# ScalarE scales U and the outputs of graphs 0 to 5, and all engines get new orders

## The edit

`act_support` makes U for tails 0 and 1 (graphs 0 to 5) on ScalarE from `scales` = rstd x DINV, which VectorE computes in one small instruction; `act_norm2` makes their outputs on ScalarE as rstd x R2 + `shifts`. VectorE keeps both for graphs 6 and 7. The order of calls changes on TensorE, ScalarE and VectorE, and slightly on GpSimd, and the PSUM places follow. TensorE gets five idle bf16 matmuls of 512 columns after `spread(0)`. The verdict moves behind the last outputs, and the last two stores are those of graph 7 and graph 6, in place of those of graphs 4 and 5 and of graph 7.

```diff
 TAIL_GRAPHS = [(0, 1, 2, 3), (4, 5), (6,), (7,)]
 TAILS = len(TAIL_GRAPHS)
-STORES = [0, 2, 1, 3]
+STORES = [0, 1, 3, 2]
...
+SCALED = (0, 1)
 TAIL_DVE = ["stats1", "moments1", "U", "stats2", "moments2", "norm2"]
 TAIL_ACT = ["log", "root1", "rstd1", "root2", "rstd2"]
+SCALED_DVE = ["stats1", "moments1", "scales", "stats2", "moments2", "shifts"]
+SCALED_ACT = ["log", "root1", "rstd1", "U", "root2", "rstd2", "norm2"]
...
+        def done(t, name):
+
+            on_act = name in (SCALED_ACT if t in SCALED else TAIL_ACT)
+            steps = (SCALED_ACT if on_act else SCALED_DVE) if t in SCALED else (TAIL_ACT if on_act else TAIL_DVE)
+            return (act_tail if on_act else dve_tail)[t], at(steps, 0, name)
...
             spread(0)
+            idles("X00", 5)
+            lin1(0)
+            turn("direct", 0)
             degrees(0)
-            lin1(0)
+            starts(0)
+            project(0)
+            spread(1)
             degrees(1)
-            project(0)
-            centred()
-            turn("direct", 0)
             project(1)
-            starts(0)
-            spread(1)
-            lin2(0, 1)
             lin2(0, 0)
             lin1(1)
-            folded()
+            lin2(0, 1)
+            starts(1)
+            centred()
             look_up(0, 0, 0)
+            turn("direct", 1)
+            look_up(0, 1, 0)
+            look_up(0, 1, 1)
+            spread(2)
             bd_product()
-            look_up(0, 1, 0)
             messages(0, 0, 0)
-            look_up(0, 1, 1)
...
+            tail_lin1(1)
+            residual(1, 0)
+            lin2(5, 1)
+            tail_lin2(1, 0)
+            lin2(5, 0)
+            tail_out(0)
             messages(0, 1, 3)
             messages(0, 1, 2)
-            lin2(4, 1)
-            messages(4, 0, 1)
+            messages(4, 0, 2)
             messages(4, 0, 3)
-            messages(4, 0, 2)
-            tail_out(0)
-            messages(4, 1, 1)
-            lin2(5, 0)
-            lin2(5, 1)
-            tail_lin1(1)
-            residual(1, 0)
             messages(5, 0, 2)
-            tail_lin2(1, 0)
+            messages(5, 1, 3)
             tail_lin1(2)
+            tail_out(1)
+            tail_lin1(3)
             residual(2, 0)
-            messages(5, 1, 3)
+            residual(3, 0)
             tail_lin2(2, 0)
-            tail_lin1(3)
-            residual(3, 0)
-            tail_out(1)
             tail_lin2(3, 0)
-            count_bad()
             tail_out(2)
             tail_out(3)
+            count_bad()
...
+            def act_support(t):
+                eng.wait_ge(*done(t, "scales"))
+                for j, g in enumerate(TAIL_GRAPHS[t]):
+                    last = eng.activation(U[:, g, :], twin(t, j)[1], ACT.Copy, scale=scales[:, g:g + 1])
+                last.then_inc(act_tail[t], 1)
+
+            def act_norm2(t):
+                eng.wait_ge(*done(t, "shifts"))
+                for g in TAIL_GRAPHS[t]:
+                    last = eng.activation(OUT[:, g, :], R2[:, g, :], ACT.Identity, bias=shifts[:, g:g + 1], scale=rstd[1][:, g:g + 1])
+                last.then_inc(act_tail[t], 1)
 
...
-            negatives(0)
+            squares(0)
+            gauss(0)
+            exp_bias()
             make_choose()
-            squares(0)
-            exp_bias()
-            gauss(0)
-            negatives(1)
-            copy_degrees(0)
             exp1(0, 1)
             lay_b2(0, 0)
-            log1(0, 1)
-            copy_degrees(1)
-            lay_b2(0, 1)
             exp1(0, 0)
             copy_turned("direct", 0)
             log1(0, 0)
+            distance(0, 0)
+            squares(1)
+            copy_features(0)
+            copy_degrees(0)
+            gauss(1)
+            lay_b2(0, 1)
+            distance(0, 1)
...
+            exp1(5, 0)
+            exp1(5, 1)
             exp2(0)
-            squares(5)
+            negatives(0)
             log2(0)
-            gauss(5)
-            exp1(4, 0)
-            lay_b2(4, 1)
-            log1(4, 0)
-            lay_b2(4, 0)
-            exp1(4, 1)
-            exp1(5, 1)
-            log1(4, 1)
-            scale(0, 0)
-            exp1(5, 0)
+            log1(5, 0)
+            copy_y(1)
+            log1(5, 1)
             lay_b2(5, 0)
-            log1(5, 1)
-            log1(5, 0)
             lay_b2(5, 1)
-            copy_y(1)
             exp2(1)
             log2(1)
-            scale(0, 1)
+            scale(0, 0)
+            act_support(0)
+            scale(1, 0)
             copy_y(2)
+            act_support(1)
+            copy_y(3)
             exp2(2)
             log2(2)
-            scale(1, 0)
-            copy_y(3)
             exp2(3)
             log2(3)
+            scale(0, 1)
+            scale(1, 1)
             scale(2, 0)
             scale(3, 0)
+            act_norm2(0)
+            act_norm2(1)
+            scale(3, 1)
             scale(2, 1)
-            scale(1, 1)
-            scale(3, 1)
...
+                if t in SCALED:
+                    eng.tensor_tensor(scales[:, own(t)], rstd[0][:, own(t)], DINV[:, own(t)], ALU.mult).then_inc(dve_tail[t], 1)
+                    return
...
+                if t in SCALED:
+                    eng.wait_ge(*done(t, "U"))
...
+                if t in SCALED:
+                    eng.scalar_tensor_tensor(shifts[:, own(t)], mv[1][:, own(t), 0], -1.0, rstd[1][:, own(t)], ALU.mult, ALU.mult)\
+                       .then_inc(dve_tail[t], 1)
+                    return
...
+            rank(0, "left")
+            split_direct(0, "rest")
+            rank(0, "more")
+            split_direct(0, "mid")
+            counts(0, "found")
+            split_direct(0, "lo")
+            counts(0, "count")
             columns(0, "upper")
...
+            stats_of(1, 0)
             biased(0)
+            message(5, 0)
+            moments_of(1, 0)
             sum2(0)
+            support(1)
             stats_of(0, 1)
-            message(5, 0)
+            biased(1)
             moments_of(0, 1)
-            message(5, 1)
+            sum2(1)
+            stats_of(1, 1)
+            moments_of(1, 1)
+            stats_of(2, 0)
             norm2(0)
-            stats_of(1, 0)
-            moments_of(1, 0)
-            support(1)
-            stats_of(2, 0)
-            biased(1)
             moments_of(2, 0)
-            sum2(1)
+            stats_of(3, 0)
+            moments_of(3, 0)
             support(2)
-            stats_of(3, 0)
+            support(3)
             biased(2)
-            moments_of(3, 0)
-            stats_of(1, 1)
+            biased(3)
             sum2(2)
-            support(3)
+            norm2(1)
+            sum2(3)
             stats_of(2, 1)
-            biased(3)
+            stats_of(3, 1)
+            moments_of(3, 1)
             moments_of(2, 1)
+            norm2(3)
+            norm2(2)
             keep_verdict()
...
-            degree()
             biased_features(0)
             biased_features(1)
             adj_eye(0)
+            degree()
             adj_eye(1)
```

More of the change, by code:

```diff
@@ L185, in gnn_kernel @@
         mv = [sb(f"mv{i}", [P, OWN, 2]) for i in (0, 1)]
+        scales, shifts = sb("scales", [P, OWN]), sb("shifts", [P, OWN])
         root, rstd = ([sb(f"{n}{i}", [P, OWN]) for i in (0, 1)] for n in ("root", "rstd"))
@@ L311, in store @@
         def store(eng, t):
-            eng.wait_ge(dve_tail[t], at(TAIL_DVE, 0, "norm2"))
+            eng.wait_ge(*done(t, "norm2"))
             eng.dma_start(stored(t), of(OUT, t)).then_inc(s_out, 16)
@@ L507, in tail_lin2 @@
                     eng.wait_ge(*taken("wp"))
-                eng.wait_ge(act_tail[t], at(TAIL_ACT, 0, "log"))
+                eng.wait_ge(*done(t, "log"))
                 for j, g in enumerate(pairs(t)[b]):
@@ L517, in tail_out @@
                 eng.wait_ge(s_AI, TAIL_GRAPHS[t][0] // GRAPHS + 1)
-                eng.wait_ge(dve_tail[t], at(TAIL_DVE, 0, "U"))
+                eng.wait_ge(*done(t, "U"))
                 for j, g in enumerate(TAIL_GRAPHS[t]):
@@ L547, in _ @@
+            starts(1)
+            centred()
             look_up(0, 0, 0)
+            turn("direct", 1)
+            look_up(0, 1, 0)
+            look_up(0, 1, 1)
+            spread(2)
             bd_product()
-            look_up(0, 1, 0)
             messages(0, 0, 0)
-            look_up(0, 1, 1)
             look_up(0, 0, 1)
-            turn("direct", 1)
             lin2(1, 0)
[L555 to L559, removed]
@@ L560, in _ @@
-            messages(0, 1, 1)
             look_up(1, 0, 0)
             look_up(1, 1, 0)
+            look_up(1, 1, 1)
+            look_up(1, 0, 1)
             turn("list", 0)
-            messages(1, 1, 0)
+            lin1(2)
             spread(3)
-            look_up(1, 0, 1)
-            lin2(2, 0)
-            look_up(1, 1, 1)
-            lin1(3)
[L570 to L575, removed]
@@ L576, in _ @@
-            turn("list", 1)
```

(236 more changed lines are left out.)

## The program it belongs to

```python
def _L0_gnn_ref(r, e, A, W1, b1, W2, b2, Wa, Wd1, bd1, Wd2, bd2):
    offsets = jnp.linspace(0.0, CUTOFF, NG)
    g = jnp.exp(coeff * (e[:, :, :, None] - offsets) ** 2)
    h = ssp(jnp.einsum('bijg,fg->bijf', g, W1) + b1)      # ssp: softplus - ln 2
    Wf = jnp.einsum('bijf,gf->bijg', h, W2) + b2
    rf = jnp.einsum('bjd,fd->bjf', r, Wa)
    Am = A[:, :, :, None]
    y = jnp.einsum('bjf,bijf->bif', rf, Wf * Am * Am)
    y = ssp(jnp.einsum('bif,df->bid', y, Wd1) + bd1)
    return jnp.einsum('bid,ed->bie', y, Wd2) + bd2

def _L1_gnn_ref(x, adj, weight, bias):
    adj = adj + jnp.eye(N)[None]
    d_inv_sqrt = adj.sum(axis=2) ** (-0.5)
    adj_norm = d_inv_sqrt[:, :, None] * adj * d_inv_sqrt[:, None, :]
    return jnp.einsum('bnm,bme->bne', adj_norm, jnp.einsum('bnd,de->bne', x, weight)) + bias

x = _layernorm(x + _L0_gnn_ref(x, adj, adj, ...))
x = _layernorm(x + _L1_gnn_ref(x, adj, ...))
```

## Where the time went without the edit

| what | value |
| --- | --- |
| time, median of 3 runs | 71.53 us (71.39 to 72.69) |
| the profiled execution, its own time | 71.82 us |
| its span on the slowest core | 70.1 us (cores: 68.4 to 70.1) |
| mean granted TensorE clock of the cores | 0.959 to 0.980 |

### One profiled run, no edit

How to read it: one execution, slowest core, us unless ns; L and a number is a source line. 1 busy time by engine, 2 the same in 40 slices (tenths; PEclk the granted TensorE clock), 3 DMA queues, 4 the chain that set the end, 5 groups by cost and what they waited for, 6 DMA issues and landing times.

```text
span 70.1 us, 1441 instructions; the slowest of 8 cores (68.4 to 70.1 us)
## 1 busy us (share of the span) xinstructions
PE 60.8 (87%) x393; PEld 47.4 (68%) x393; DVE 54.0 (77%) x276; ACT 48.4 (69%) x113; POOL 16.2 (23%) x45
## 2 busy tenths in 40 slices
PE   2939999999999999999999999999999999982000
PEld 1139819885998849794999753858999999641000
DVE  3149999689999999989999970034999975899900
ACT  0727649999999899998980299997982356633600
POOL 6889130780000000000001999500000000020000
PEclk9999999999999999999999999999999999999655
DMA  0959940000000000000000000000000003000040
GB/s 0 185 102 247 278 146 6 0 0 0 0 9 0 0 5 0 0 0 0 9 5 0 0 0 0 0 0 0 0 0 9 0 0 144 6 5 0 17 142 9
DMA packets 2314, 2.32 MB, mean 33 GB/s; under 512 B 248, under 2 KB 1920, under 8 KB 2304
## 3 DMA queue, kind: packets, MB, share of 16 engines
q1 hardware_dynamic: 2144, 2.14, 12.2%
q10 hardware_dynamic: 160, 0.07, 0.3%
HBM read 1.68 MB, written 0.52 MB: 31 GB/s over the span
## 4 chain that ended last, share of the span: by engine, by line
PE 81%; DVE 7%; DMA 5%; issue 1%; ACT 1%
PE bank L463 17%; PE bank L480 16%; PE bank L454 10%; PE bank L403 7%; PE bank L501 5%; DMA diag_rows_sb<-diagonal 5%; PE bank L510 4%; PE bank L390 4%; PE bank L492 3%; PE bank L431 3%; PE bank L373 3%; PE bank L520 2%; DVE R L1098 2%; PE bank L440 1%; DVE OUT L1105 1%
## 5 line engine op out<-in xcount | busy, mean ns | idle before, releaser
L463 PE MATMUL bank<-later_weights,H 128*128 128x128 f32 x96 | 13.0, 282 | 0.0
L463 PEld LDWEIGHTS bank<-later_weights,H 128*128 128x128 f32 x96 | 11.5, 191 | 2.1 <-issue 1.7
L480 PE MATMUL bank<-hot,Z 128*128 128x128 f32 x80 | 10.8, 278 | 0.0
L480 PEld LDWEIGHTS bank<-hot,Z 128*128 128x128 f32 x80 | 9.9, 192 | 0.2
L677 ACT ACTIVATE EX<-bank,first_weights 128x512 f32<-128x512 f32 x12 | 8.2, 689 | 1.5 <-PE bank L454 1.5
L685 ACT ACTIVATE H<-EX,halfc 128x512 f32<-128x512 f32 x12 | 8.6, 722 | 0.0
L1356 POOL TENSOR_SCALAR XTB<-XT,cols 128x512 f32<-128x512 f32 x2 | 3.1, 1578 | 22.8 <-DVE packed_list L911 22.8
L454 PE MATMUL bank<-G,first_weights 64*128 64x512 f32 x24 | 7.7, 724 | 0.0
L1021 DVE TENSOR_SCALAR hot<-OFF,ranks,squareD 128x128 f32<-128x128 f32 x24 | 7.2, 362 | 0.0
L692 ACT ACTIVATE bank<-b_rows 128x512 f32<-128x512 f32 x12 | 7.2, 599 | 0.0
L1038 DVE TENSOR_TENSOR Z<-bank,rows 128x512 f32<-128x512 f32 (+1 forms) x10 | 5.8, 577 | 1.1 <-PE bank L463 1.1
(11 more groups left out here) (153 smaller groups left out, 125.1 us busy)
## 6 DMA issues: line engine op xcount, KB each, us to landing
XT<-x_features SPq DMA_DIRECT2D x2, 256.0 KB, 5.5
A<-adjT SPq DMA_DIRECT2D x2, 128.0 KB, 2.8
A<-adjT SPq DMA_DIRECT2D x1, 256.0 KB, 6.2
out_nodes<-OUT SPq DMA_DIRECT2D x1, 256.0 KB, 2.0
later_weights<-weights SPq DMA_DIRECT2D x1, 192.0 KB, 5.8
later_weights<-w2a SPq DMA_DIRECT2D x1, 128.0 KB, 4.6
out_nodes<-OUT SPq DMA_DIRECT2D x1, 128.0 KB, 1.7
first_weights<-first SPq DMA_DIRECT2D x1, 102.0 KB, 3.9
```

The lines of the kernel that those rows point to most:

```text
L463: last = eng.matmul(bank(stay)[:, bass.ts(p, P)], H[i][:, bass.ts(p, P)], W2T, start=False, stop=p == SLOTS - 1, skip_group_check=True)
L480: last = eng.matmul(bank(stay)[:, bass.ts(g - TAIL_GRAPHS[t][0], P)], Z[u][i][:, p, :], scatter(u, i, p), start=begins, stop=False, skip_g ...
```

## Measured

New time over old: 1.042, so slower.

The change made the kernel slower: 74.39 us median (74.25 to 74.97) against 71.67 us before, a ratio of 1.042 with a 95% interval of 1.036 to 1.048. Medians count all runs, ratios and intervals only those outside a slower state that some executions on eight cores fall into whatever the kernel.

A forecast was written before the change was run, and what follows sets the result against it. The prediction took TensorE to bound the kernel from 4.72 to 61.4 us, with VectorE taking over at the end. Its sum was 71.53 + 0.25 (start) + 0 (middle) - 0.6 (end) = 71.2 us, range 70.0 to 72.5.

The forecast's parts named there:

- the late verdict: End: the verdict comes behind the last outputs and graph 7's store waits for it, about +0.4 us.
- the middle: From 12 to 61 us: VectorE's removed work and ScalarE's new work hide behind TensorE, 0 us, with a risk upwards.
- bring TensorE to its full rate by the first `lin1`: Start: idle matmuls have TensorE at full rate by the first `lin1`, 1.06 us instead of 2.01, giving back 0.95 us.
- `degrees(0)`, done later: Start: idle matmuls fill the wait and `degrees(0)` comes later as added TensorE work, 1.2 us more.
- the start: Start of the kernel: later `degrees(0)` and the full rate by the first `lin1` together, +0.25 us.
- the last stage, up to the last output: End: 1.0 us shorter, through two outputs moved to ScalarE (-0.58 us) and graphs 6 and 7 side by side (-0.4 us).
- Taking two of the last three outputs from VectorE: End: the outputs of graphs 4 and 5 go to ScalarE, off a nearly full VectorE, -0.58 us.
- graphs 6 and 7 side by side: End: both graphs go through the last stage together, another -0.4 us of waiting between engines.
- The slower way that the prediction named: Start and 12 to 18 us: no full rate brought forward (+0.95 us), ScalarE makes TensorE wait another 1 us; about 73.1 us.

## Review

### Why the prediction was wrong

The prediction gave 71.2 us, a small gain; measured were 74.39 us against 71.67.

The main cause of the loss is how TensorE's wait for the first Gaussians was filled. Before, `degrees(0)` filled it. The change put five idle matmuls (their results are never read) there and aimed them at a PSUM bank that still held the edge values. So TensorE stood idle for 0.78 us until ScalarE had read that bank, and on the slowest cores the idle matmuls then took 2.31 us and held the first `lin1` back by 1.63 us; `degrees(0)` had still to be done behind it. With the same five matmuls in a free bank, and nothing else altered, the kernel took 72.72 us, and with `degrees(0)` back in their place it also took 72.72 us: either gives back 1.67 of the 2.72 us, by the medians. The second cause is the late verdict. With `degrees(0)` back and the verdict early as well, two of four runs took 71.35 and 71.71 us, the time of before; the other two took 72.75 and 72.93 us, so by the median (72.23 us) 0.6 us is not accounted for.

Point by point:

- For the middle the prediction counted 0. This held in its result. From the first `lin2` (the first matmul that reads H) to the last `tail_lin2` the slowest core took 47.31 us after and 47.53 before, although the chain of waits moved to ScalarE and VectorE for much of it.
- The prediction had the idle matmuls bring TensorE to its full rate by the first `lin1`, which was to give back 0.95 us. This step failed, and it was the costliest. On the slowest core the `lin1` took 2.08 us as before, and it started 1.63 us after the Gaussians were ready, where the slowest core of before started it 0.25 us after and the sum had no term for a delay. Nothing in the old trace showed the wait for the bank; the new table of PSUM places did, with the edge values (E0) and the output of the first `lin1` (X00) in one bank. The 0.95 us were also there on one core only: before the change the first `lin1` took 2.08 us on the slowest core and 1.13 to 1.19 us on the other seven.
- The prediction put `degrees(0)`, done later, at 1.2 us. On the slowest core the stretch between the first `lin1` and the first `lin2` took 0.65 us more: about 1.0 us for `degrees(0)`, less 0.3 us for a product (`centred`) that moved behind the first `lin2`. In all the start cost 2.25 us, 0.21 us of it a later load, where +0.25 us was forecast.
- The prediction had the last stage, up to the last output, get 1.0 us shorter. This failed too: it took 4.67 us after and 4.65 before. Taking two of the last three outputs from VectorE was to save 0.58 us; the row of outputs on VectorE went from 0.87 us for three to 0.77 us for two, since the second now waited for its rstd. The scaling on ScalarE is a gain all the same: with VectorE scaling again, in the new orders, the last stage took 6.14 us and the kernel 76.14 us at the least. So the new orders cost this stage 1.5 us and the scaling gave it back; the 0.4 us that graphs 6 and 7 side by side were to save does not show.
- The prediction put the late verdict at 0.4 us. That was too small: from the last output to the end of the span took 4.44 us in place of 3.39. The last store of SyncE was issued by 69.99 us, 1.2 us after the last output. Not only the reduction and the cast (until 69.13 us) but also SyncE's reading of the value stands ahead of that store.
- The slower way that the prediction named, that the idle matmuls do not bring the rate forward and ScalarE makes TensorE wait for 1 us, ended at 73.1 us. On the slowest core the first half came true. The second did not: TensorE had no gap between the first `lin1` and the first `lin2` there.

That the cores differ by so much is part of the loss, for the metric is the slowest of eight. After the change the profiled cores spanned 69.7 to 73.2 us, before it 68.4 to 70.1. Before, five of the six cores that started early waited for a load of the adjacency ahead of `degrees(1)` (up to 1.06 us), so that a late start could cost less than itself: core 3 began 1.2 us later than they did and reached its first `lin2` 0.6 us later. With the idle matmuls the length from the end of the first `lin1` to the last `tail_lin2` was 51.9 to 52.1 us on the four cores with slow idle matmuls and 51.9 us on two of the others, so what was lost at the start was kept.

That the rate matters beside the wait is shown by two further runs. With the idle matmuls taken out and nothing in their place, TensorE idled for 1.53 us and the kernel took 74.96 us. Four cores then ran the first `lin1` in 2.08 us; two others ran it in 1.13 us, but right behind it their granted clock fell to 0.50, and one of them took 1.91 us for `project(0)`, which takes 1.05 us at full rate. With nine warm-up matmuls in place of five, so that TensorE was busy until the diagonal came, all eight cores ran the idle matmuls in about 1.25 us and the kernel took 73.18 us. The Trainium skill, on its page "TensorE: Matmul & The Clock Gate", section "What's actually happening", says that the throttled state is the default and that activity releases it, and that the number of slow matmuls at a kernel's start changes from run to run. The traces agree: five equal matmuls took 1.25 us on four cores and 2.31 us on the other four in one execution. What exactly decided between the two on a given core was not settled; core 5 of the changed kernel had no gap ahead of `spread(0)` and was still slow.

### What to carry to other kernels

Filler work for a wait must not itself wait: give idle matmuls a bank that is free from the start, or better, fill the wait with work that has to be done anyway. When the order of work changes, read the table of PSUM places too. Look at all the cores before a slow stretch is priced: the slowest one sets the time, but what it could win may not be there on the others. And keep what all engines wait for at the end, such as a verdict, ahead of the last output.

### What the runs showed of the hardware

TensorE ran at about half its rate while the profile's granted clock stood at its upper level. The busy times by stretch of the changed kernel's core 1 (TensorE, its weight loads, VectorE, ScalarE, GpSimd, granted clock, DMA share, GB/s):

```profile
6.00:9.00 3.00, 2.22 (x8) 1.11 (x8) 2.96 (x21) 1.95 (x4) 2.04 (x4) 1.00 0.94 278
9.00:12.00 3.00, 3.00 (x7) 0.65 (x5) 2.30 (x18) 0.19 (x1) 0.00 (x0) 1.00 0.14 45
```

The granted clock is 1.00 (2.4 GHz) in both, yet the five idle matmuls began 0.45 us apart and not 0.24 us as on core 4, where it reads 1.00 too. So the durations of equal matmuls have to be compared, at the start of a kernel above all.

The granted clock can fall as well. Core 7 of the kernel without idle matmuls, where TensorE had idled for 1.53 us up to 6.96 us:

```profile
8.00:10.00 2.00, 2.00 (x13) 1.91 (x12) 1.70 (x12) 1.87 (x4) 0.64 (x1) 0.64 0.61 210
10.00:12.00 2.00, 2.00 (x10) 1.79 (x9) 1.63 (x14) 1.19 (x3) 0.00 (x0) 0.51 0.02 4
```

The first `lin1` had run in 1.13 us at a granted clock of 1.00; then the clock was at its lower level (0.50, 1.2 GHz) until about 12 us. Two of the eight cores showed this. Two others with the same gap kept both the clock and the rate; what decided is open.

A 128x128 ACTIVATE whose scale and bias are both columns took 481 ns, VectorE's TENSOR_SCALAR for the same tile 346 ns:

```profile
L772 ACT ACTIVATE OUT<-R,shifts,rstd x6: 480/481/482, 65.1 to 67.1; 128x128 f32<-128x128 f32 x6
...
L1141 DVE TENSOR_SCALAR OUT<-R,mv,rstd x2: 346/346/347, 68.0 to 68.4; 128x128 f32<-128x128 f32 x2
```

The Trainium skill, page "ScalarE: Activation LUTs", section "What ACT_TABLE_LOAD costs", gives 186 ns + 0.833 ns per column and about 93 ns for each such column operand, which makes an estimate of 479 ns. The trace agrees with its 481 ns. In a row, where one overlaps the next, the six took 0.39 us each (2.32 us).
